# An attention block with a modulated layer behind it: scores evicted by VectorE in three rounds, the first step reordered, the last P turned by TensorE

### What is the reference?

```python
q, k, v = split(x @ c_attn_w + c_attn_b)
k = concat([cond @ uk_w.T + uk_b, k]); v = concat([cond @ uv_w.T + uv_b, v])   # key 0: the image
scores = einsum('bhqd,bhkd->bhqk', q, k) / sqrt(32)
scores = where(kj <= qi + 1, scores, -10000.0) + mask
out = einsum('bhqk,bhkd->bhqd', softmax(scores), v) @ c_proj_w + c_proj_b
x = x + out
w = weight * cond[:, None, :] / sqrt(512); w = w * rsqrt(sum(w * w, axis=2) + 1e-8)
x = x + einsum('boi,bil->bol', w, x.reshape(b, 512, 128)).reshape(b, 128, 512)
```

### What does the change do?

Scores now come in three rounds (three, three and two units), with eight matmuls of V behind each. VectorE evicts them by a multiplication with a tile that holds the scale and, above the diagonal, zero; GpSimd adds -10000 above the diagonal to the row mask instead of writing to all scores, and takes over the low part of x from VectorE. In a step VectorE makes both low parts of Q before it transposes P's second batch; in the first step the low parts of K and Q, and the reciprocal for the modulated layer, stand before that transpose, and the image's value columns are made by four TensorE transposes of the value rows, which ScalarE copies out first. In the last step P is turned by 32 TensorE transposes into PSUM, copied out by VectorE and ScalarE, without the blocks and the trip through DRAM; the modulated layer of the pair before the last stands behind the last projection, and the last pair's has PSUM and SBUF of its own. The last store is in two halves.

```diff
+        ROUNDS = (range(0, 3), range(3, 6), range(6, 8))
+        KIMG, VROW, DN, VIMG = range(4)
+        BANKS = att[:, 0, :], A[:, 0, :], att[:, 2, :], A[:, 1, :]
+        v_rows = cond_st[:, 0]
...
-            mask_out = pool.to_reg(MASK_OUT)
+            nc.gpsimd.memset(causal_scale[:], QSCALE).then_inc(causal_step, 1)
+            nc.gpsimd.memset(causal_floor[:], 0.0).then_inc(causal_step, 1)
+            pool.wait_ge(causal_step, 2)
+            for t, fill in ((causal_scale, 0.0), (causal_floor, MASK_OUT)):
+                nc.gpsimd.affine_select(out=t[:, 0:P], in_=t[:, 0:P], compare_op=ALU.is_ge, fill=fill, base=0,
+                                        pattern=[[-1, P]], channel_multiplier=1).then_inc(causal_ready, 1)
+            pool.wait_ge(causal_ready, 2)
...
+            def floor_mask(p):
+                pool.wait_ge(mask_loaded[p.slot], p.dma())
+                rows = maskb[:, p.slot, :, 0:P]
+                nc.gpsimd.tensor_tensor(rows, rows, causal_floor[:].unsqueeze(1).to_broadcast([P, 2, P]),
+                                        ALU.add).then_inc(floor_done, 1)
...
+            def keep_xT_lo(p):
+                pool.wait_ge(xhi_done, p.count(1, 1))
+                nc.gpsimd.tensor_tensor(xT_lo[:, p.slot], xT[:], xT_hi[:, p.slot].bitcast(F32),
+                                        ALU.subtract).then_inc(xlo_done, 1)
...
             def step(p, back, ahead):
-                for b in range(2):
-                    for g in range(2):
-                        pool.wait_ge(s_kept, p.count(4, 2 * b + g + 1))
-                        s = S[b][:, 8 * g:8 * g + 8, 0:P]
-                        nc.gpsimd.affine_select(out=s, in_=s, compare_op=ALU.is_ge, fill=mask_out, base=0,
-                                                pattern=[[0, 8], [-1, P]], channel_multiplier=1)\
-                            .then_inc(sel_done, 1)
+                if ahead:
+                    keep_xT_lo(p.at(1))
...
+                if ahead:
+                    floor_mask(p.at(1))
...
                 if ahead:
                     keep_xT_hi(p.at(1))
-                for n in range(4):
-                    act.wait_ge(s_done, p.count(4, n + 1))
-                    if back and n % 2 == 0:
-                        act.wait_ge(blocks_done, p.at(-1).count(2, n // 2 + 1))
-                    heads = slice(8 * (n % 2), 8 * (n % 2) + 8)
-                    scores = att[:, :, 0:2 * KPAD].rearrange("p j (c k) -> p j c k", c=2)
-                    nc.scalar.activation(S[n // 2][:, heads, :].rearrange("p (c j) k -> p j c k", c=2),
-                                         scores[:, :, :, 0:KEYS], ACT.Copy, scale=QSCALE).then_inc(s_kept, 1)
-                    if not back and n < 2:
-                        keep_l_hi(n)
-                exps(p, 0, range(0, 12))
+                if not back:
+                    keep_l_hi(0)
+                    keep_l_hi(1)
+                cuts = (12, H) if ahead else (6, 12)
+                exps(p, 0, range(0, cuts[0]))
                 if back:
                     keep_aT_hi(p.at(-1), 0)
-                exps(p, 0, range(12, H))
+                exps(p, 0, range(cuts[0], cuts[1]))
                 if back:
                     keep_aT_hi(p.at(-1), 1)
+                if not ahead:
...
                 if not back:
+                    act.wait_ge(unit_done, VROW + 1)
+                    nc.scalar.activation(v_rows, BANKS[VROW], ACT.Copy).then_inc(unit_kept, 1)
+                    exps(p, 1, range(0, 8))
                     keep_image(VIMG, vimgT, uvbias)
-                exps(p, 1, range(H))
+                exps(p, 1, range(H) if back else range(8, H))
...
+            def keep_turned(b, c):
+                act.wait_ge(turned, NC * b + c + 1)
+                src, dst = turned_heads(b, c)
+                nc.scalar.activation(dst, src, ACT.Copy).then_inc(turned_act, 1)
...
-            def row_max(p, b, g):
...
+            def keep_scores(p, r):
+                units = ROUNDS[r]
+                dve.wait_ge(s_done, p.count(3, r + 1))
+                if p.k == 0:
+                    dve.wait_ge(causal_ready, 2)
+                for b in range(2):
+                    kept = [n for n in units if n // NC == b]
+                    if not kept:
+                        continue
+                    first, at = kept[0] % NC, kept[0] - units[0]
+                    scores = att[:, :, KPAD * at:KPAD * (at + len(kept))].rearrange("p j (c k) -> p j c k", k=KPAD)
+                    heads = slice(HC * first, HC * (first + len(kept)))
+                    nc.vector.tensor_tensor(
+                        S[b][:, heads, :].rearrange("p (c j) k -> p j c k", j=HC), scores[:, :, :, 0:KEYS],
+                        causal_scale[:].unsqueeze(1).unsqueeze(1).to_broadcast([P, HC, len(kept), KEYS]),
+                        ALU.mult).then_inc(s_kept, len(kept))
+            def row_max(p, b, h0, h1):
+                dve.wait_ge(floor_done, p.count(1, 1))
+                dve.wait_ge(s_kept, p.count(8, NC * b + (h1 + HC - 1) // HC))
+                for h in range(h0, h1):
...
+            def keep_turned(b, c):
+                dve.wait_ge(turned, NC * b + c + 1)
+                src, dst = turned_heads(b, c)
+                nc.vector.tensor_copy(dst, src).then_inc(turned_dve, 1)
...
             def make_vrow():
-                dve.wait_ge(unit_done, VROW + 1)
+                dve.wait_ge(rows_loaded, 16 * 3)
+                nc.vector.tensor_tensor(vb_bc, vb_bc, uvb_bc, ALU.subtract).then_inc(vrow_ready, 1)
+                dve.wait_ge(unit_kept, 2)
                 dve.wait_ge(vrow_ready, 1)
-                nc.vector.tensor_tensor(vrow_st, vb_bc, BANKS[VROW], ALU.subtract).then_inc(vrow_ready, 1)
-            keep_xT_lo(Pair(0))
+                nc.vector.tensor_tensor(vrow_st, vb_bc, v_rows, ALU.subtract).then_inc(vrow_ready, 1)
...
-                transpose_blocks(p, 1)
+                invert_demod_root()
                 keep_k_lo(p.at(1))
                 keep_q_lo(p.at(1), 0)
                 keep_q_lo(p.at(1), 1)
-                invert_demod_root()
+                transpose_blocks(p, 1)
...
-                if ahead:
-                    keep_xT_lo(p.at(1))
-                row_max(p, 0, 0)
-                row_max(p, 0, 1)
-                row_max(p, 1, 0)
-                row_max(p, 1, 1)
+                keep_scores(p, 0)
+                row_max(p, 0, 0, 6)
+                keep_scores(p, 1)
+                row_max(p, 0, 6, H)
+                keep_scores(p, 2)
+                row_max(p, 1, 0, H)
+                if not ahead:
+                    return last_step(p)
...
                 if ahead:
                     keep_q_lo(p.at(1), 0)
-                if back:
-                    transpose_blocks(p, 1)
-                if ahead:
                     keep_q_lo(p.at(1), 1)
+                transpose_blocks(p, 1)
...
+            def last_step(p):
+                keep_v(p, 0)
+                keep_aT_lo(p.at(-1), 0)
+                keep_v(p, 1)
+                invert_sum(p, 0)
+                keep_aT_lo(p.at(-1), 1)
+                first_residual(p.at(-1), 0)
+                first_residual(p.at(-1), 1)
+                keep_turned(0, 0)
+                keep_turned(0, 1)
+                invert_sum(p, 1)
+                keep_turned(0, 2)
+                keep_turned(0, 3)
+                keep_turned(1, 1)
+                keep_aT_lo(p, 0)
+                keep_turned(1, 3)
+                keep_yx_lo(p.at(-1), 0)
+                keep_yx_lo(p.at(-1), 1)
+                keep_aT_lo(p, 1)
+                first_residual(p, 0)
+                first_residual(p, 1)
+                keep_yx_lo(p, 0, y_hi, y_lo)
+                keep_yx_lo(p, 1, y_hi, y_lo)
+                demodulate(p.at(-1), A)
+                demodulate(p, late)
...
-                for n in range(4):
-                    b = n // 2
-                    if n:
-                        pe.wait_ge(s_kept, p.count(4, n))
-                    for half in range(2):
-                        c = 2 * (n % 2) + half
-                        to = slice(KPAD * half, KPAD * half + KPAD)
+                for r, units in enumerate(ROUNDS):
+                    if r:
+                        pe.wait_ge(s_kept, p.count(8, units[0]))
+                    for n in units:
+                        b, c, at = n // NC, n % NC, n - units[0]
+                        to = slice(KPAD * at, KPAD * at + KPAD)
...
                     last.then_inc(s_done, 1)
-                    for _ in range(6):
+                    for _ in range(8):
                         next(v_steps, None)
...
             def attend(p, b):
-                pe.wait_ge(p_placed[b], p.count(16, 16))
+                if p.k == LAST.k:
+                    pe.wait_ge(turned_dve, NC + 2 * b)
+                    if b:
+                        pe.wait_ge(turned_act, 2)
+                else:
+                    pe.wait_ge(p_placed[b], p.count(16, 16))
```

(164 more changed lines are left out.)

### What did one profiled run look like?

How to read it: one execution, slowest core, us unless ns; L and a number is a source line. 1 busy time by engine, 2 the same in 40 slices (tenths; PEclk the granted TensorE clock), 3 DMA queues, 4 the chain that set the end, 5 groups by cost and what they waited for, 6 DMA issues and landing times.

```text
span 2268.5 us, 60851 instructions
## 1 busy us (share of the span) xinstructions
PE 2228.2 (98%) x22632; PEld 1977.9 (87%) x22632; DVE 1841.6 (81%) x6542; ACT 1537.9 (68%) x5654; POOL 1162.8 (51%) x976
## 2 busy tenths in 40 slices
PE   8999999999999999999999999999999999999996
PEld 7798898888888888988988988988988888889885
DVE  6888888888788888888888888888888888888883
ACT  6677676676676676776776766766766766766762
POOL 3554554554554545545545545545545545555452
PEclk9999999999999999999999999999999999999997
DMA  6666666766667666667667667567667666666663
GB/s 225 191 175 178 204 173 187 205 175 191 192 181 198 188 180 203 180 183 206 178 181 208 173 182 208 169 191 200 181 191 198 180 194 189 181 201 185 181 194 93
DMA packets 166713, 423.92 MB, mean 187 GB/s; under 512 B 15760, under 2 KB 32144, under 8 KB 149648
## 3 DMA queue, kind: packets, MB, share of 16 engines
q1 hardware_dynamic: 166416, 420.03, 64.1%
HBM read 251.93 MB, written 168.03 MB: 185 GB/s over the span
## 4 chain that ended last, share of the span: by engine, by line
PE 90%; DMA 4%; POOL 2%; DVE 2%; issue 1%; SPq 0%; ACT 0%; POOLq 0%; DVEq 0%
PE B L759 16%; PE A L721 10%; PE B L721 10%; PE B L723 10%; PE B L722 10%; PE A L723 10%; PE A L722 10%; PE att L784 9%; PE att L795 5%; DMA pT<-p_blocks 2%; POOL S L318 2%; DMA p_blocks<-pB 1%; DVE pB L566 1%; POOL yx L307 1%; DVE S L548 1%
## 5 line engine op out<-in xcount | busy, mean ns | idle before, releaser
L318 POOL TENSOR_TENSOR S<-S,rz 128x512 f32<-128x512 f32 x512 | 554.8, 1108 | 531.4 <-DVE rz L559 531.4
L409 ACT ACTIVATE S<-S,nmax 128x129 f32<-128x129 f32 x2048 | 794.5, 405 | 0.1
L548 DVE CUSTOM_DVE_ANT_0 S<-S,maskb 128x129 f32<-128x129 f32 x2048 | 622.9, 370 | 70.8 <-POOL S L361 70.2
L466 ACT ACTIVATE S<-att 128x1032 f32<-128x1032 f32 x256 | 265.9, 1039 | 563.5 <-PE att L784 563.5
L361 POOL TENSOR_SCALAR_AFFINE_SELECT S<-S 128x1024 f32<-128x1024 f32 x256 | 291.7, 1140 | 490.9 <-ACT S L466 490.9
L409 ACT ACTIVATION_READ_ACCUMULATOR S<-S,nmax 128x1 f32 x2048 | 415.3, 203 | 0.0
L566 DVE STREAM_TRANSPOSE pB<-S 128x2048 f32<-128x2048 f32 x128 | 295.2, 2307 | 78.9 <-POOL S L318 78.9
L721 PE MATMUL A<-yx_hi,l_hi 128*128 128x256 f32 x1024 | 288.8, 282 | 8.7 <-DVE yx_lo L510 8.7
L721 PE MATMUL A<-xT_hi,w_hi 128*128 128x256 f32 x1024 | 293.7, 287 | 0.5 <-DVE w_lo L510 0.5
L722 PE MATMUL A<-yx_lo,l_hi 128*128 128x256 f32 x1024 | 287.4, 281 | 0.0
L723 PE MATMUL A<-yx_hi,l_lo 128*128 128x256 f32 x1024 | 287.3, 281 | 0.0
(11 more groups left out here) (82 smaller groups left out, 5400.4 us busy)
## 6 DMA issues: line engine op xcount, KB each, us to landing
p_blocks<-pB SPq DMA_DIRECT2D x512, 256.0 KB, 4.1
pT<-p_blocks SPq DMA_DIRECT2D x128, 1024.0 KB, 5.9
xT<-in_xt SPq DMA_DIRECT2D x64, 512.0 KB, 5.0
xin<-in_x SPq DMA_DIRECT2D x64, 512.0 KB, 5.5
vrow<-v_rows SPq DMA_DIRECT2D x64, 512.0 KB, 4.1
out<-xb SPq DMA_DIRECT2D x64, 512.0 KB, 8.5
maskb<-in_mask SPq DMA_DIRECT2D x64, 128.0 KB, 8.5
S<-in_wqkv SPq DMA_DIRECT2D x4, 512.0 KB, 7.9
```

The lines of the kernel that those rows point to most:

```text
L318: nc.gpsimd.tensor_tensor(s, s, rz[:, b, heads].unsqueeze(2).to_broadcast([P, HC, P]), ALU.mult).then_inc(norm_done, 1)
L409: last = nc.scalar.activation(S[b][:, h, :], S[b][:, h, :], ACT.Exp, bias=nmax[:, b, h:h + 1], accum_out=zsum[:, b, h:h + 1])
L466: nc.scalar.activation(S[n // 2][:, heads, :].rearrange("p (c j) k -> p j c k", c=2), scores[:, :, :, 0:KEYS], ACT.Copy, scale=QSCALE).the ...
L548: last = nc.vector.tensor_tensor_reduce(out=S[b][:, h, :], in0=S[b][:, h, :], in1=maskb[:, p.slot, b, :], scale=1.0, scalar=LOWEST, op0=AL ...
```

### How long did it take before?

| | |
|---|---|
| median of 3 executions | 2269.9 us (2268.71 to 2276.1) |
| the profiled execution | 2270.28 us, span 2268.5 us |
| PE busy | 2228.2 us, 98% |
| DVE busy | 1841.6 us, 81% |
| ACT busy | 1537.9 us, 68% |
| POOL busy | 1162.8 us, 51% |
| mean granted TensorE clock | 0.991 of full speed |

### What happened to the run time?

Faster: a run takes 1.2% less time than it did.

With the change the kernel takes 2242.5 us (median of 4 executions, 2240.4 to 2246.0) against 2269.3 us before: a ratio of 0.9877, 95% interval 0.9853 to 0.9901, 27 us less.

| us | before | after | difference |
|---|---|---|---|
| start to the scores of pair 2 | 101.9 | 109.6 | +7.7 |
| 61 steps, to the scores of pair 63 | 2096.5 | 2078.4 | -18.1 |
| from there to the end | 70.2 | 54.0 | -16.1 |
| most common step, mean step | 34.31, 34.37 | 33.96, 34.07 | -0.35, -0.30 |

A forecast was written before the change was run, and what follows sets the result against it. The prediction took TensorE, 98% busy, to set the period in the middle. Gains of 8 us in the middle, 13 at the end and 3 at the start sum to 24 off 2269.9, so 2246 us; 8-in-10 range 2228 to 2262.

The forecast's parts named there:

- The middle's term: Middle steps: one round of scores fewer per pair saves 0.36 us x 62 = 22 us at most; 8 us booked.
- VectorE's eviction of 1548 elements: Between rounds in the middle: takes 2.1 us, as long as TensorE's eight V products, with nothing left for semaphores.
- P's trip through DRAM: In the middle: keeps its length while batch 1's transpose comes a little later; one reason to book 8 of 22 us.
- The end: Last P: 14.2 us on the path replaced by perhaps 2 us of TensorE transposes and copies; 13 us gained.
- the older pair's modulation: At the end: fills the wait of the last pair's residual; counted within the 13 us gained.
- The start: Second pair's scores wait 3.78 us for Q's low part; K and Q ahead of P's blocks save about 3 us.
- The way to slower: VectorE's eviction misses TensorE by 0.3 us in two rounds of each pair: 2291 us; chance of slower 0.08.

### Why was the prediction right, and where it was not?

The prediction said 2246 us from three terms: 8 us gained in the middle, 13 at the end, 3 at the start. The kernel took 2242.5 us, against 2269.3. The terms measured 18.1, 16.1 and -7.7: two were too small, and one had the wrong sign. That the sum of 24 us came so near the measured 27 is in part luck: the middle gave 10 us more than booked, and the start 11 us less.

**The main cause.** The larger part is in the middle: 61 steps went from 34.37 to 34.07 us in the mean, 18.1 us in all. TensorE sets the step, and loses some 0.36 us with every round of scores between the V products, 0.15 us going in and 0.21 us coming out by the starts of its matmuls; the change has one round fewer per step, and the most common step fell by 0.35 us, from 34.31 to 33.96. That only pays together with taking GpSimd's mask pass from between the eviction and the row maxima. With three rounds alone the kernel took 2341.6 us, since the maximum of the first batch came 10.3 us into the step instead of 8.8, and the engines of the softmax and not TensorE set the step. With three rounds and the causal mask added to the row mask, ScalarE still evicting, the most common step was again 33.96 us and the kernel took 2243.6 us with the old start and the old end. With the whole change but four rounds it took 2277.7 us. Of what the change does in a step, then, the rounds and the mask make the gain; with three rounds it makes no difference to the most common step who evicts.

**The middle's term, 8 us of at most 22.** The mechanism was right, its size was booked too low. The prediction gave each round saved 0.36 us, 22 us in all, and booked a third of it. It let VectorE's eviction of 1548 elements take 2.1 us, scaled from a smaller one of 0.684 us for 512, and found nothing left beside eight V products of 2.1 us. The eviction took 1.77 us: 516, 1032 and 1548 elements took 0.69, 1.23 and 1.77 us, so each further 516 cost 0.54 and a fixed 0.15 us did not scale. It ended 0.05 to 0.10 us ahead of the scores that wait for it. What the prediction set aside for P's trip through DRAM was there, but small: weight loads waited 7.3 us for P in the middle 2000 us, where it had been 3.9. These 3.4 us are about the 3.3 between 61 x 0.35 = 21.4 and 18.1. What the prediction did not say is that three rounds need the mask pass gone.

**The end, 13 us.** The prediction took 14.2 us of transpose and DRAM trip off the path and put about 2 us of turning in their place. The last attention product now starts 31.9 us after the scores of its pair, 13.1 us earlier than before: from the end of the last normalization to it are 2.5 us, where it had been 14.2. The whole tail is 16.1 us shorter. With the trip put back alone the tail was 71.4 us against 54.0, so the trip is the cause. The other 3.0 us lie behind that product, and the prediction had no term for them. Before, TensorE's granted clock was 0.77 to 0.82 of full speed there, after waits of 6.8 us for P and 3.7 us for the residual; now it is 0.99 to 1.00, and the last projection's matmuls start within 5.5 us instead of 7.4, the last modulated layer's within 5.7 instead of 7.0. That the older pair's modulation would fill the residual's wait holds only beside the short turning: with the trip put back, the new order left the tail 1.2 us longer than it had been before the change.

**The start, where the prediction failed.** It booked 3 us gained, because K's and Q's low parts no longer stand behind P's blocks. That wait did shrink, from 3.78 to 2.04 us; what is left is mostly ScalarE's high part of Q (0.84 us) and VectorE's low part (0.88 us) behind TensorE's last product of Q, which no order of P's blocks removes, so 3 us were not to be had. But the new order put another wait ahead of it: VectorE makes the value rows before the row maxima of batch 1, and the rows come from a copy that ScalarE makes behind sixteen exponentials and behind TensorE's product. VectorE stood still for 6.2 us, and the start grew by 7.7 us. With the row maxima put ahead of the value rows, and nothing else, the scores of pair 2 began 8.2 us earlier and the kernel took 2236.5 us, in one execution; about 1 us of the 8.2 may be TensorE's clock, which also differed. The step that failed is reading the diff for the wait it removes and not walking the new order of VectorE's queue through the first step.

**The way to slower.** The prediction's strongest way to a longer time was VectorE missing TensorE in two rounds of each step. With four rounds and six V products behind each that did happen in one round of each step: a switch cost 0.47 us in the mean instead of 0.37. With three rounds and eight V products it did not.

### What carries over to other kernels?

Fewer switches between kinds of matmul pay for each one saved, but a larger batch of work per switch starts the engines behind it later; look at what stands between the larger eviction and its first consumer before making it larger. When an engine gets a new wait, list what stands behind it in that engine's queue: here one line in the first step cost 7.7 us of the 34.2 us gained elsewhere. For one last block a trip through DRAM is pure latency, and with TensorE's transposes and copies in its place the last attention product came 13 us earlier.

The runs also point past the change. Three rounds with ScalarE evicting, the causal mask added to the row mask, and the old first step needed 98.5 us to the scores of pair 2 and 2074.8 us for the 61 steps, against 109.6 and 2078.4 with the change; with the changed tail of 54.0 us that would be a span of about 2227 us instead of 2242. This is an estimate from parts of two runs, and no run shows it.

### What did the runs show of the hardware?

A switch from 128-row V products to the 32-row products of the scores left TensorE's weight loads idle for 0.36 to 0.37 us: 0.36 with ScalarE evicting in four rounds and in three, 0.37 with VectorE in three, and 0.38 to 0.40 with VectorE in four, in the step shown, where the eviction was not late. By the starts of the matmuls a round costs 0.36 us, of which 0.15 are spent going in and 0.21 coming out. The Trainium skill, "TensorEngine Tiling (Array Packing)", section "Key Properties", says that changing the tiling mode drains the engine; the trace agrees, with these idle weight loads, and shows the price.

VectorE's row maxima, two operands from SBUF, took 1.17 to 1.22 us beside a mask pass of GpSimd and 0.28 without one; their mean over the kernel fell from 370 to 293 ns with the pass gone. In the changed kernel's first step one took 2.47 us beside GpSimd's subtraction of 2.45 us:

```profile
31.54 2.47 DVE L614 CUSTOM_DVE_ANT_0 S<-S,maskb 128x129 f32<-128x129 f32 x1
```

```profile
31.41 2.45 POOL L355 TENSOR_TENSOR xT_lo<-xT,xT_hi 128x1024 fp32r<-128x1024 f32 x1
```
